# Attention and mixture-of-experts kernel: the third stack's loads put behind the first rows of negated maxima, and two of those row loads issued by ScalarE

### What is the reference?

```python
q = _heads(Q @ W_Q.T + b_Q)          # Q = layernorm(x), K = V = ctx_1024
k = _heads(K @ W_K.T + b_K)
v = _heads(V @ W_V.T + b_V)
scores = jnp.einsum('bhqd,bhkd->bhqk', q, k) * scale
probs = jax.nn.softmax(scores, axis=-1)
attn = jnp.einsum('bhqk,bhkd->bhqd', probs, v)
...
return attn @ W_O.T + b_O
...
x = x + _L0_xattn_ref(_layernorm(x, axis=-1), ctx_1024, ctx_1024, ...)
x = x + _L0_ffn_ref(_layernorm(x, axis=-1), ...)
```

### What does the change do?

The two loads of constant rows of the third stack stay where they were, ahead of the stores; its nine other loads are issued after the first group's row loads. The row loads of the first group no longer wait for the third stack's loads, only for its two constant rows. SyncE issues two of the four, and ScalarE issues the other two, right after it has written `nrow`. Later groups are as before.

```diff
+        def wait_first_bias(eng):
+            eng.wait_ge(*freed(("negmax", 0)))
+            eng.wait_ge(stk_loaded[1], stack_count(1))
+            eng.wait_ge(stk_loaded[2], 32)
+        def bias_row(eng, g, r):
+            c, row = r // 2, r % 2 * HP + BIAS_ROW + RSTEP * (r // 2)
+            eng.dma_start(raw(QS[g % SLOTS][row:row + 1, :, :]), nrow[GH * c:GH * c + GH, :]).then_inc(bias_loaded[g % 2], 16)
...
+            def copy_const_rows(s):
+                for stk in (KS, QS):
+                    sp.dma_start(raw(stk[s][BIAS_ROW::RSTEP, :, :]), raw(stk[0][BIAS_ROW::RSTEP, :, :]))\
+                        .then_inc(stk_loaded[s], 16)
             def load_stack(g):
...
-                if g < SLOTS:
-                    for stk in (KS, QS):
-                        sp.dma_start(raw(stk[s][BIAS_ROW::RSTEP, :, :]), raw(stk[0][BIAS_ROW::RSTEP, :, :]))\
-                            .then_inc(stk_loaded[s], 16)
-                else:
+                if g >= SLOTS:
...
                 if g:
                     sp.wait_ge(exp_done, tile_at[("negmax", g)] + 1)
                 else:
-                    sp.wait_ge(*freed(("negmax", g)))
-                    for s in range(1, SLOTS):
-                        sp.wait_ge(stk_loaded[s], stack_count(s))
-                for c in range(2):
-                    for tb in range(2):
-                        r = tb * HP + BIAS_ROW + RSTEP * c
-                        sp.dma_start(raw(QS[g % SLOTS][r:r + 1, :, :]), nrow[GH * c:GH * c + GH, :])\
-                            .then_inc(bias_loaded[g % 2], 16)
+                    wait_first_bias(sp)
+                for r in range(4) if g else range(2):
+                    bias_row(sp, g, r)
...
                 if c == 5:
+                    copy_const_rows(1)
                     load_stack(1)
+                    copy_const_rows(2)
                     sp.dma_start(woraw, woP).then_inc(ld_wo, 16)
...
-                    load_stack(2)
             load_bias(0)
+            load_stack(2)
...
                         act.activation(nrow, ring_bank(st)[0:2 * GH, :], ACT.Copy).then_inc(slot_empty(st), 1)
+                        wait_first_bias(act)
+                        for r in range(2, 4):
+                            bias_row(act, 0, r)
                         continue
```

### What did one profiled run look like?

One profiled execution on the slowest core, in us unless ns is written; L12 is line 12 of the kernel. 1 busy time (PEld: TensorE's weight loads), 2 busy tenths in 40 slices (PEclk: granted clock), 3 DMA queues, 4 the chain that ended last, 5 costly groups with the idle time before them and its releaser, 6 DMA issues.

```text
span 351.4 us, 6970 instructions
## 1 busy us (share of the span) xinstructions
PE 320.0 (91%) x2556; PEld 191.3 (54%) x2556; DVE 264.3 (75%) x439; ACT 220.0 (63%) x395; POOL 146.2 (42%) x204
## 2 busy tenths in 40 slices
PE   5898997999999999999999999999999796999980
PEld 2585564333333333333355345344899785899980
DVE  5789986799999999999976970895966645744535
ACT  6563534698989989899865886865134442555610
POOL 6025488004025254456663356375110265325550
PEclk9999998599999999999999999999999899899996
DMA  7569894006033070642609705102401023801545
GB/s 274 231 189 347 283 337 157 0 5 216 31 117 136 13 238 4 185 124 84 227 9 306 192 6 154 34 14 93 139 2 62 30 76 101 289 33 62 195 151 179
DMA packets 29402, 46.75 MB, mean 133 GB/s; under 512 B 6468, under 2 KB 20676, under 8 KB 27876
## 3 DMA queue, kind: packets, MB, share of 16 engines
q1 hardware_dynamic: 27400, 40.91, 36.8%
q0 software_dynamic: 1968, 5.38, 4.2%
HBM read 26.77 MB, written 15.23 MB: 120 GB/s over the span
## 4 chain that ended last, share of the span: by engine, by line
PE 62%; DVE 15%; DMA 8%; ACT 4%; issue 4%; POOL 3%; SPq 2%; POOLq 0%; ACTq 0%; DVEq 0%
PE psum L1255 18%; PE psum L1442 18%; PE psum L1309 15%; PE psum L1315 8%; DVE negm L1144 3%; ACT PB L794 2%; POOL xs_d L726 2%; DMA PB<-in_ctxT_dram 2%; POOL ys_d L731 1%; PE psum L1352 1%; DMA PB<-ys_d 1%; DMA EWT<-SWH 1%; PE psum L1373 1%; ACT TMP L850 1%; SPq L436 1%
## 5 line engine op out<-in xcount | busy, mean ns | idle before, releaser
L1144 DVE TENSOR_REDUCE negm<-psum 128x1 f32<-128x1024 f32 x128 | 154.4, 1223 | 14.4 <-PE psum L1315 13.7
L794 ACT ACTIVATE PB<-psum 128x512 f32<-128x512 f32 x256 | 138.4, 598 | 33.4 <-PE psum L1309 25.1
L1442 PE MATMUL psum<-PB,VA 128*17 128x256 f32 x1024 | 81.0, 390 | 2.8 <-ACT TMP L850 2.1
L1309 PE MATMUL psum<-EWT 64*128 64x512 f32 x160 | 61.0, 467 | 2.8 <-DMA EWT<-xn 2.3
L1255 PE MATMUL psum<-EWT,WH 128*128 (+2 forms) x348 | 56.7, 313 | 2.2 <-ACT TMP L829 1.3
L1315 PE MATMUL psum<-EWT 64*128 64x512 f32 x160 | 53.6, 451 | 2.0 <-DVE negm L1144 1.8
L1255 PEld LDWEIGHTS psum<-EWT,WH 128*128 128x128 f32 x348 | 48.2, 199 | 6.4 <-issue 4.7
L1309 PEld LDWEIGHTS psum<-EWT 64*128 64x128 f32 x160 | 25.9, 194 | 34.7 <-ACT PB L794 25.7
L1442 PEld LDWEIGHTS psum<-PB,VA 128*17 128x17 f32 x1024 | 17.4, 95 | 47.0 <-issue 35.4
L1315 PE MATMUL psum<-S 64*128 64x512 f32 x96 | 34.5, 488 | 0.7 <-ACT xn L869 0.5
L1309 PE MATMUL psum<-S 64*128 64x512 f32 x96 | 32.4, 462 | 0.0
(11 more groups left out here) (219 smaller groups left out, 438.3 us busy)
## 6 DMA issues: line engine op xcount, KB each, us to landing
RAW<-in_ew_dram SPq DMA_DIRECT2D x16, 256.0 KB, 3.1
xs_d<-VA SPq DMA_DIRECT2D x1, 3212.5 KB, 15.2
EWT<-ks_d SPq DMA_DIRECT2D x12, 256.0 KB
EWT<-qs_d SPq DMA_DIRECT2D x24, 128.0 KB
S<-ks_d SPq DMA_DIRECT2D x9, 256.0 KB
S<-qs_d SPq DMA_DIRECT2D x18, 128.0 KB
ks_d<-SWH SPq DMA_DIRECT2D x4, 512.0 KB, 5.0
PB<-ys_d SPq DMA_DIRECT2D x8, 256.0 KB, 4.3
```

What stands on the lines that cost most here:

```text
L794: act.activation(PB[:, n % PR, i * N:(i + 1) * N], bank[t % 3], ACT.Exp, scale=DK ** -0.5).then_inc(exp_done, 1)
L1144: dve.tensor_reduce(negm[:, g % 2, r // QT, r % QT:r % QT + 1], psum[:, k0:k0 + 2, :].rearrange("p a n -> p (a n)"), AX.X, ALU.max, negate ...
L1309: pe.matmul(bank[t % 3], KS[s][rows, j, kp * P:(kp + 1) * P], QS[s][rows, j, :], start=True, stop=True).then_inc(scores_done, 1)
L1442: last = pe.matmul(acc[32 * j:32 * j + DK + 1, cols], VA[:, b, kp + KP * kk, GH * hg + j, :], PB[:, (4 * q + j) % PR, kk * N:(kk + 1) * N] ...
```

### How long did it take before?

| what | before |
|---|---|
| time, median of 3 runs | 355.21 us (353.68 to 355.51) |
| profiled execution: its own time | 353.21 us |
| profiled execution: span | 351.4 us |
| mean granted TensorE clock | 0.968 |
| PE / DVE / ACT / POOL busy | 320.0 / 264.3 / 220.0 / 146.2 us |
| `negm` maxima on VectorE, L1144 | x128, 1223 ns each |
| exponentials on ScalarE, L794 | x256, 598 ns each |
| chain that ended last | PE 62%, DVE 15%, DMA 8%, ACT 4%, SPq 2% |

### What happened to the run time?

Change in run time: -0.74%.

| | before | after |
|---|---|---|
| median of 18 executions each | 354.35 us (352.20 to 361.53) | 352.64 us (348.50 to 356.94) |
| ratio | | 0.9926, 95% interval 0.9897 to 0.9956 |
| profiled execution: span | 351.4 us | 346.8 us |
| profiled execution: mean granted clock | 0.968 | 0.988 |

A forecast was written before the change was run, and what follows sets the result against it. At the entry TensorE was taken to wait for row loads, then run at half clock; VectorE's maximum paces units at full clock. 2.3 + 2.7 = 5.0 us off 355.2 gives 350.2 us; predicted 350.4 us, range 348.6 to 353.4 us.

The forecast's parts named there:

- TensorE is ready at 55.69 us and waits until 57.96 us for the row loads: Ahead of the first score: TensorE stands idle 2.27 us until the first rows of negated maxima are loaded.
- SyncE's queue makes the rows late, by 6.02 us of issuing for the nine loads, and two queues halve the issuing: Entry: SyncE's 6.02 us on nine loads and stores delays the rows; issuing on two queues takes 1.9 instead of 3.71 us.
- The idle 2.27 us goes, 2.3 us of gain: Ahead of the first score: rows arrive at about 54.4 or 55.5 us, before TensorE is ready at 55.69 us; gain 2.3 us.
- The clock falls behind this idle time and the change saves it, 2.7 us: At 59 to 69 us: without the idle time the clock most likely stays at 2.4 GHz; three units save 2.7 us.
- Nothing later takes the gain back: After the entry stretch: all engines simply start earlier, so the 5.0 us stays.
- The nine loads cost nothing behind the row loads: Third stack: loads issued from about 53.2 to 59.3 us, first needed near 68 us, so no cost.
- The way to slower: Entry: ScalarE's issues hold its last V evacuations, and the nine loads delay the first score; about 357 us, slower 0.03.
- the other branch: Entry: the clock falls all the same after the change; 353 us expected, no separate chance given.
- the whole clock term: At 59 to 69 us: the forecast's second gain, half clock avoided over three units, 2.7 us.

### Why the direction was right and a third of the size came

**The main cause.** The kernel's median is 1.7 us lower (354.35 to 352.64 us) because TensorE no longer waits for the first rows of negated maxima: it idled 2.27 and 2.14 us before the first score in two traces of the kernel before, and with the nine loads of the third stack behind the row loads it idled not at all. Between ScalarE's first and second write of such rows the kernel before took 21.70 us at full clock, and the changed kernel 19.90 us. Over 51 and 28 executions, brought to equal clock, the difference is 1.75 us (1.4 to 2.1); for this, 0.32 us was taken off each span for each us at half clock, the slope of a line through the executions. With the nine loads moved and all four row loads issued by SyncE, the stretch was 19.90 us too; with two row loads issued by ScalarE and the nine loads ahead of the stores as before, TensorE still waited 1.70 us and the kernel was not faster (ratio 1.0057). So the move of the nine loads brings the whole gain, within the half microsecond or so that these executions resolve.

**Point by point.**

- *TensorE is ready at 55.69 us and waits until 57.96 us for the row loads.* Right; the wait came in each trace of the kernel before that had no filler in it, and is gone in each of the changed one.
- *SyncE's queue makes the rows late, by 6.02 us of issuing for the nine loads, and two queues halve the issuing.* The first half is right, and the second brought nothing. Counted from the start of ScalarE's write of the rows, SyncE began to issue the row loads after 2.28 us in the kernel before, and after 0.60 us with the nine loads moved and SyncE issuing all four; the four issues took 3.71 and 2.70 us; the last row landed 1.27 us after its issue in both. That is 2.7 us earlier in all, and TensorE had other work until then. Two queues did halve the issuing (1.49 and 1.79 us for two loads each), but the stretch is 19.90 us with them and without them. The queue is not the only thing that the nine loads hold up. With ScalarE issuing two rows by 53.58 us and the nine loads still ahead of the stores, the nine loads had landed by 50.35 us, but the stores behind them kept the DMA engines full (share 1.05 at 52 to 56 us, against 0.05 at 52 to 54 us in the changed kernel): ScalarE's rows were through only at 56.65 us, the last row landed at 57.87 us and the last store at 57.97 us. The Trainium skill, in "DMA: Bandwidth & Descriptors", section "Issuing engines are not separate DMA queues", says that transfers started by several engines share the same DMA engines and that a second issuer saves only the sequencer's time. By that rule ScalarE's part should bring next to nothing, and the runs agree: 19.90 us with it and 19.90 us without it.
- *The idle 2.27 us goes, 2.3 us of gain.* Somewhat too large: 1.8 us. The chain of the changed kernel shows what took over. Between the first score and the first product with V it runs through ScalarE's last evacuation of V, VectorE's clearing of the accumulator and three maxima at VectorE's pace, work that the wait had hidden:

```profile
56.28 0.61 ACT VA L765
56.90 0.17 issue
57.06 0.48 DVE psum L1165
57.55 3.34 DVE negm L1151 x3
```

- *The clock falls behind this idle time and the change saves it, 2.7 us.* This is the term that was mis-sized, and the size of the miss hangs on it. One trace was taken for every execution. In a second trace of the unchanged kernel TensorE idled 2.14 us at the same place and the granted clock stayed at 1.00 from 59 to 69 us; in the first it was 0.50 there. Where the clock fell it cost about 3.2 us, more than the 2.7 us forecast, but it does not fall each time. And the changed kernel can lose clock at the same place without any idle time: its second trace has 0.83 from 59 to 69 us and 1.46 us more in the stretch. In the mean the change lowers the half-clock time (the time at 1.2 GHz, worked out from the mean clock of each execution) from 26.0 to 20.3 us, at 0.32 us for each 1.8 us of time, with a wide interval (0.7 to 3.0 us); in the median execution it is 21.1 us before and 19.7 us after, worth 0.5 us. The Trainium skill, "TensorE: Matmul & The Clock Gate", part 1, section "What's actually happening", says that the monitor which sets the clock does not restart with a kernel, so that the point of the switch differs from run to run. The two traces of one kernel, 0.50 and 1.00 behind the same wait, agree with that, though they do not show the reason.
- *Nothing later takes the gain back.* Right as far as the kernel's own work goes: the first traces' lead of 4.56 us at the second write of rows is still 4.57 us at 223.30 against 218.73 us. But the clock has a second place to fall, at 207 to 230 us. It did in three of eight traces (the unchanged kernel, the changed one, and the one with all four rows issued by SyncE), and cost 19.95 - 16.38 = 3.6 us, 4.8 us and 5.9 us between the last write of rows and the sums of the sixth group.
- *The nine loads cost nothing behind the row loads.* Right; they were issued by 59.4 us, and no unit waited for them.
- *The way to slower: ScalarE's issues hold its last evacuations of V, or the nine loads delay the first score.* Neither came: the last evacuation starts 0.10 us after the first score with ScalarE's issues and 0.11 us after it without them, and TensorE did not wait ahead of the first score.

**The forecast time.** The forecast was 350.4 us (its sum says 350.2 us), the measured median 352.64 us. The sum began at 355.2 us, the median of three executions of the unchanged kernel; over 18 it is 354.35 us. What came nearest is the other branch, 353 us if the clock falls all the same, which keeps the gain from the wait alone. That the first pair of traces differed by 5.13 us between the two writes of rows, as forecast, is luck of the draw: it is the gain from the wait and one half-clock stretch that the next trace of the unchanged kernel did not have there.

**Why the two profiled executions differed by 4.6 us and the medians by 1.7 us.** The first trace of the unchanged kernel had the half-clock stretch at the entry, the first trace of the changed one had it nowhere in the attention (mean clock 0.988, the highest of its 18 executions, which go down to 0.952). The pair flatters the change by the whole clock term. The medians of 18 executions show mainly the 1.8 us that does not hang on the clock. The means of the same executions, 355.5 and 352.6 us, show 2.9 us, some of the clock term too: the unchanged kernel has a group of long executions (4 of these 18, and 20 of 51 later ones, at 357.8 us or more), and the changed kernel has none above 356.9 us in 28.

**What stays open.** Whether the idle time of 2.2 us itself raises the chance of the fall at the entry was not settled. With a wait of 1.70 us and one of 2.27 us the clock fell behind it, with one of 5.49 us already during it, with one of 2.14 us not at all; with the wait filled by matmuls it did not, in one trace. The lower mean half-clock time of the changed kernel (5.7 us less, interval 2.1 to 9.3) is in line with it, but does not show at which place it is saved: none of the unchanged kernel's long executions was traced. And the two other kernels with a wait left in had no more half-clock time than the unchanged one: 24.0 us with 1.70 us of waiting, 23.5 us with 5.49 us.

### What carries over to other kernels?

A half-clock stretch in one trace is one draw: before a change is credited with it, take a second trace of the same kernel and a line of span against half-clock time over many executions, and enter the term with its chance. When a small transfer on the critical path comes late, look at the DMA share around it as well as at the queue: what counts is what is still under way when it is issued, here the stores, and what pushed that so late, here loads that nobody needed yet. Those can be moved behind it, while a second issuing engine waits for the same DMA engines. Where idle time is removed, follow the chain on to what was hidden in it, and take only the difference.

### What did the runs show of the hardware that was not expected?

- The same program on the same data fell to half clock at different places: 0.50 from 59 to 69 us in one trace of the unchanged kernel and 1.00 in another; 1.00 and 0.70 at 207 to 224 us in the same two.
- Each us at half clock cost about 0.32 us in this kernel, not the 0.5 us that a kernel bound by TensorE throughout would lose. VectorE's maxima of 1.22 us each and idle time also bound these stretches; how much each of them covers was not taken apart.
- With the DMA share at 1.05 when it was issued, the last 8 KB row load landed 3.42 us after the start of its issue and 2.10 us after the end of it; with the share at 0.04 (52 to 54 us), the last of four landed 1.27 us after the end of its issue (54.08 to 55.35 us).
- Four issues of the row loads took 3.71 us while the DMA share was 1.04 and 2.70 us while it was 0.04.
